# Chunk 0's lead-in in another order, loads placed among the row loads, and side work at other steps

**Profiler page.** The page is one execution under the profiler, slowest core; times in us unless marked ns, Lnnn a source line. Parts: engine busy times, 40 slices in busy tenths (PEclk is TensorE's granted clock), DMA queues, the critical chain, the costliest instruction groups (busy, mean ns, idle before and its releaser), DMA issues. The chain is left out here.

```text
span 416.6 us, 4183 instructions
## 1 busy us (share of the span) xinstructions
PE 310.7 (75%) x1119; PEld 164.7 (40%) x1119; DVE 309.5 (74%) x474; ACT 238.8 (57%) x514; POOL 285.0 (68%) x235
## 2 busy tenths in 40 slices
PE   3639676799797798889788899486976789606980
PEld 1414222344343353234364336142444446306970
DVE  2325788398979599988999989999576798732760
ACT  3377999359787348899339886356816410101430
POOL 2125688989878999897989977877920326540575
PEclk9887989589998899999989899699998955555995
DMA  5384589948545424543415655245300076239311
GB/s 175 99 336 129 148 210 203 279 133 198 172 120 145 158 94 158 176 148 125 151 51 168 152 176 127 51 95 133 88 13 2 6 256 276 95 114 289 117 41 36
DMA packets 39785, 58.78 MB, mean 141 GB/s; under 512 B 3692, under 2 KB 24377, under 8 KB 39506
## 3 DMA queue, kind: packets, MB, share of 16 engines
q1 hardware_dynamic: 38098, 54.31, 44.3%
q0 software_dynamic: 1664, 4.20, 2.8%
HBM read 49.03 MB, written 9.74 MB: 141 GB/s over the span
## 5 line engine op out<-in xcount | busy, mean ns | idle before, releaser
L554 POOL TENSOR_TENSOR arena<-arena 128x1024 f32<-128x1024 f32 (+1 forms) x80 | 153.5, 1937 | 15.3 <-DMA arena<-bc_rows 9.0
L1344 PE MATMUL ps<-arena,consts 128*128 128x512 f32 x256 | 130.9, 649 | 24.7 <-DVE arena L989 24.7
L978 DVE TENSOR_TENSOR_SCAN ps<-ps,arena 128x1024 f32<-128x1024 f32 (+1 forms) x60 | 111.7, 1861 | 9.7 <-ACT ps L788 6.4
L788 ACT ACTIVATE ps<-arena,neg_a 128x510 f32<-128x510 f32 (+1 forms) x160 | 89.0, 588 | 5.0 <-DVE arena L978 4.0
L1344 PEld LDWEIGHTS ps<-arena,consts 128*128 128x128 f32 x256 | 49.0, 203 | 90.8 <-issue 48.8
L989 DVE TENSOR_TENSOR arena<-ps,arena 128x1024 f32<-128x1024 f32 (+1 forms) x60 | 60.5, 1008 | 6.1 <-PE ps L1344 1.6
L565 POOL TENSOR_TENSOR arena<-arena 128x1024 f32<-128x1024 f32 (+1 forms) x20 | 38.4, 1920 | 21.0 <-DVE arena L978 10.8
L624 ACT ACT_TABLE_LOAD x37 | 47.5, 1283 | 1.4 <-PEq L1556 0.7
L978 DVE TENSOR_TENSOR_SCAN arena<-ps,arena 128x1024 f32<-128x1024 f32 (+1 forms) x20 | 37.1, 1856 | 6.7 <-ACT ps L788 6.7
L1248 PE MATMUL ps<-h_t,w_conv 128*128 128x512 f32 (+7 forms) x80 | 34.0, 581 | 5.6 <-DVE w_conv L921 3.4
L785 ACT ACTIVATE ps<-consts 128x4 f32<-128x4 f32 (+1 forms) x58 | 9.9, 170 | 45.8 <-DVE arena L989 39.4
(11 more groups left out here) (163 smaller groups left out, 446.2 us busy)
## 6 DMA issues: line engine op xcount, KB each, us to landing
arena<-bc_rows SPq DMA_DIRECT2D x48, 512.0 KB, 4.9
arena<-bc_rows SPq DMA_DIRECT2D x32, 256.0 KB, 4.9
arena<-in_w_e SPq DMA_DIRECT2D x2, 2048.0 KB, 11.0
xe_rows<-base SPq DMA_DIRECT2D x20, 192.5 KB, 5.8
arena<-xe_rows SPq DMA_DIRECT2D x5, 514.0 KB, 7.5
mod_b<-mod_rows SPq DMA_DIRECT2D x3, 768.0 KB, 7.3
arena<-xe_rows SPq DMA_DIRECT2D x5, 256.0 KB, 5.9
pay<-mod_rows SPq DMA_DIRECT2D x8, 128.0 KB, 5.9
```

Of the source, the lines that this page charges most:

```text
L554: nc.gpsimd.tensor_tensor(drive[:, k % DRIVES, 0:NH * w].rearrange("p (h t) -> p h t", h=NH), du[:, c % 2, :, 0:w], rows[:, k % ROWS, 0:1, ...
L788: nc.scalar.activation(to[:, :, 1:T], delta[:, c % 2, j, 0:w].rearrange("p (b t) -> p b t", t=T)[:, :, 1:T], ACT.Exp, scale=neg_a[:, j, n_ ...
L978: v.tensor_tensor_scan(to[:, 0:n], decay[k % 2][:, 0:n], drive[:, k % DRIVES, 0:n], 0.0, ALU.mult, ALU.add).then_inc(S["scanned"], 1)
L1344: ins = mm(ysum[:, a:a + CH], ident, src[:, a:a + CH], start=False, stop=(k % STEPS == STEPS - 1), skip_group_check=True)
```

**Timings so far.**

| what | before |
|---|---|
| time, median of 3 (range) | 419.35 us (419.23 to 419.95) |
| the profiled execution | 418.47 us |
| its span | 416.6 us |
| busy: PE, DVE, ACT, POOL | 310.7, 309.5, 238.8, 285.0 us |
| first scan step starts | 38.31 us |
| first scan step of chunk 1 starts | 82.16 us |
| last scan step starts | 304.16 us |

**Computes.**

```python
mod = (silu(c) @ wmod).reshape(8, 6, 1, -1)
sa, ca, ga, sb, cb, gb = mod[:, 0], ..., mod[:, 5]      # ga, gb kept away from 0
h = layernorm(x) * (1 + ca) + sa
# in attn: rmsnorm, in_proj, conv of 4 taps, silu -> u; dbc = u @ x_proj.T; delta = softplus(...)
def step(s, inp):
    dA_t, dBu_t, C_t = inp
    s = dA_t * s + dBu_t
    return s, einsum('bdn,bn->bd', s, C_t)
# y = (ys + u * D) * silu(z); out_proj; residual; rmsnorm; MLP with gelu
x = x + ga * attn(h, ...)
h = layernorm(x) * (1 + cb) + sb
x = x + gb * moe(h, ...)   # gate, top-1, top-k by expert with a cap, MLP of the expert, scatter
```

**Change tried.** The schedule table gets other numbers nearly everywhere. In the head, the scaling of the convolution's taps goes ahead of the modulation on VectorE, and chunk 1's projections (XM, Z, HT, RMSA) go behind the start of the scan. `HEAD = 3`: the first layer norm's standardising of chunks 1 and 2, like that of chunk 0, is done on VectorE (`standardise`) and no longer on ScalarE (`ln_standard`). The first step size, `DEL_V`, becomes a stage of the table. The loads of the modulation rows, of later chunks' tokens and of the MLP weights, until now issued one after the other ahead of the row loads, become stages of the DMA queue. The residual of chunk 0 (`RES_V`) goes from 15.82 to 16.24, behind the scan of step 16.

```diff
+MOD_ORDER = (1, 0, 2, 3, 4)
+HEAD = 3
 AT = {
-    "LN_V": (-88.01, -44.06, -22.08, 3.74, 21.24),
-    "LNA_V": (-77.02, -33.07, -11.09, 8.24, 25.74),
+    "LN_V": (-88.01, -44.06, -11.09, 5.32, 15.24),
+    "LNA_V": (-77.02, -33.07, 5.16, 8.24, 31.62),
...
-    "Y_V": (15.66, 31.82, 48.24, 65.74, 79.521),
-    "RES_V": (15.82, 32.74, 48.82, 69.32, 79.563),
+    "Y_V": (15.74, 31.86, 47.82, 65.74, 79.521),
+    "RES_V": (16.24, 32.74, 48.66, 68.66, 79.563),
...
-    "SQ_A": (-89.11, -44.6, 5.327, 16.49, 37.245),
-    "RMSA_A": (-79.22, -24.83, 15.49, 27.327, 44.735),
-    "HT_A": (-69.33, -14.93, 17.49, 28.653, 48.49),
-    "SILU0_A": (-64.38, 1.327, 20.327, 37.49, 52.327),
-    "SILU1_A": (-49.55, 1.653, 20.653, 37.735, 52.653),
-    "SZ0_A": (-59.44, 3.49, 21.327, 39.327, 54.327),
-    "SZ1_A": (-39.66, 8.49, 21.653, 39.653, 54.653),
+    "SQ_A": (-85.81, -6.69, 6.817, 17.49, 34.49),
+    "RMSA_A": (-79.22, 0.49, 15.49, 29.245, 47.653),
+    "HT_A": (-66.03, 1.49, 16.49, 31.653, 48.327),
+    "SILU0_A": (-59.44, 6.163, 20.245, 36.327, 52.245),
+    "SILU1_A": (-52.85, 6.327, 20.735, 36.653, 52.735),
+    "SZ0_A": (-46.25, 6.49, 22.327, 38.327, 54.327),
+    "SZ1_A": (-39.66, 8.653, 22.653, 38.653, 54.653),
...
-    "XM0_T": (-77.81, -21.29, 15.588, 32.49, 48.49),
-    "XM1_T": (-70.74, -14.23, 15.784, 33.49, 48.735),
-    "Z0_T": (-63.68, -7.16, 17.49, 36.327, 50.49),
-    "Z1_T": (-56.61, 4.49, 18.49, 36.653, 51.49),
+    "XM0_T": (-72.03, 0.49, 16.327, 32.327, 50.196),
+    "XM1_T": (-63.04, 2.245, 16.653, 32.653, 50.392),
+    "Z0_T": (-54.05, 2.49, 17.327, 33.327, 50.588),
+    "Z1_T": (-45.05, 2.735, 17.653, 33.653, 50.784),
...
-    "NEGA_A": (-84.16,),
-    "MOD_V": (-66.03,),
-    "TAPS_V": (-55.04,),
+    "NEGA_A": (-92.41,),
+    "MOD_V": (-55.04,),
+    "TAPS_V": (-66.03,),
...
-    "LNS_A": (-94.06, -54.49, -9.99, 7.49, 26.245),
+    "LNS_A": (6.653, 7.245, 7.49, 7.735, 31.327),
+    "DEL_V": (-22.08,),
+    "MODB_S": (-59.44, 27.49, 4.49, 6.49, 30.49),
+    "XLD_S": (-79.22, -19.88, 9.653),
+    "WM_S": (9.327,),
 }
...
-            for c in range(NC):
+            def load_modulation(i):
+                c = MOD_ORDER[i]
                 b = batches(c)
                 n = b.stop - b.start
                 sp.dma_start(mod_b[:, b, :], mod_dram[b, :].unsqueeze(0).to_broadcast([P, n, 6 * D])).then_inc(S["ld_mod_b"][c], 16)
-            for c in range(2, NC):
+            def load_tokens(i):
+                c = i + 2
                 sp.dma_start(x[:, chunk(c), :], a["x"][:, chunk(c), :]).then_inc(S["ld_x"][c], 16)
...
             def ln_apply(k):
                 hk = stream_of(k)
-                if k:
-                    dve.wait_ge(S["ln_std"], k)
+                if k >= HEAD:
+                    dve.wait_ge(S["ln_std"], k + 1 - HEAD)
                 else:
-                    dve.wait_ge(S["ln_var"], 1)
-                    dve.wait_ge(S["ln_rstd"], 1)
+                    dve.wait_ge(S["ln_var"], k + 1)
+                    dve.wait_ge(S["ln_rstd"], k + 1)
                     standardise(0, x[:, chunk(k), :], hk, TILES[k])
+                if k == 0:
...
```

More of the change, by code:

```diff
@@ L51 @@
 AT = {
-    "LN_V": (-88.01, -44.06, -22.08, 3.74, 21.24),
-    "LNA_V": (-77.02, -33.07, -11.09, 8.24, 25.74),
-    "DELTA_P": (7.327, 12.49, 29.327, 45.327, 61.327),
-    "DU_P": (4.653, 13.49, 29.653, 45.653, 61.653),
-    "Y_V": (15.66, 31.82, 48.24, 65.74, 79.521),
-    "RES_V": (15.82, 32.74, 48.82, 69.32, 79.563),
-    "STREAM_V": (25.24, 47.74, 62.24, 79.24, 79.646),
-    "LN2A_V": (27.24, 48.66, 69.16, 79.542, 79.709),
-    "LG_V": (31.66, 54.24, 76.24, 79.583, 79.813),
+    "LN_V": (-88.01, -44.06, -11.09, 5.32, 15.24),
+    "LNA_V": (-77.02, -33.07, 5.16, 8.24, 31.62),
+    "DELTA_P": (-56.61, 11.49, 29.327, 45.327, 60.49),
+    "DU_P": (7.653, 13.49, 29.653, 45.653, 61.49),
+    "Y_V": (15.74, 31.86, 47.82, 65.74, 79.521),
+    "RES_V": (16.24, 32.74, 48.66, 68.66, 79.563),
+    "STREAM_V": (25.74, 47.66, 60.74, 79.24, 79.646),
+    "LN2A_V": (29.24, 48.82, 68.82, 79.542, 79.709),
+    "LG_V": (31.74, 54.24, 76.24, 79.583, 79.813),
     "R_CHOOSE_V": (79.604,),
@@ L63 @@
     "R_VALUES_V": (79.667,),
-    "R_CMP_V": (79.688, 79.73, 79.75, 79.792, 79.855, 79.897),
-    "R_CHOOSE2_V": (79.876,),
+    "R_CMP_V": (79.688, 79.73, 79.75, 79.792, 79.855, 79.876),
+    "R_CHOOSE2_V": (79.897,),
     "R_RANK_V": (79.771, 79.834, 79.938),
@@ L68 @@
     "R_VALUES2_V": (79.959,),
-    "SQ_A": (-89.11, -44.6, 5.327, 16.49, 37.245),
-    "RMSA_A": (-79.22, -24.83, 15.49, 27.327, 44.735),
-    "HT_A": (-69.33, -14.93, 17.49, 28.653, 48.49),
-    "SILU0_A": (-64.38, 1.327, 20.327, 37.49, 52.327),
-    "SILU1_A": (-49.55, 1.653, 20.653, 37.735, 52.653),
-    "SZ0_A": (-59.44, 3.49, 21.327, 39.327, 54.327),
-    "SZ1_A": (-39.66, 8.49, 21.653, 39.653, 54.653),
[L76 to L87, removed]
+    "SQ_A": (-85.81, -6.69, 6.817, 17.49, 34.49),
[5 more added lines that the diff above has]
+    "SZ1_A": (-39.66, 8.653, 22.653, 38.653, 54.653),
+    "DBC_A": (-33.07, 8.327, 23.49, 40.653, 56.327),
+    "DP0_A": (-26.47, 10.327, 26.49, 46.327, 61.49),
+    "DP1_A": (-19.88, 10.653, 29.49, 46.653, 62.327),
+    "SOFT_A": (-13.29, 11.49, 30.327, 47.327, 62.653),
+    "SQ2_A": (20.49, 35.49, 49.49, 69.49, 79.123),
+    "RMS2A_A": (21.49, 40.327, 52.49, 71.49, 79.245),
+    "H2T_A": (25.163, 41.327, 56.653, 74.49, 79.306),
+    "GELU0_A": (25.327, 41.653, 57.196, 76.196, 79.429),
+    "GELU1_A": (25.49, 44.245, 57.392, 76.392, 79.49),
+    "GELU2_A": (25.653, 44.49, 57.588, 76.588, 79.551),
+    "GELU3_A": (25.817, 44.735, 57.784, 76.784, 79.612),
+    "HMT_A": (30.653, 51.49, 72.49, 79.184, 79.796),
     "R_EXP_A": (79.368,),
@@ L91 @@
     "R_ROWS2_A": (79.919,),
-    "TR_T": (-84.87, -28.36, 12.49, 26.49, 47.245),
-    "XM0_T": (-77.81, -21.29, 15.588, 32.49, 48.49),
-    "XM1_T": (-70.74, -14.23, 15.784, 33.49, 48.735),
-    "Z0_T": (-63.68, -7.16, 17.49, 36.327, 50.49),
-    "Z1_T": (-56.61, 4.49, 18.49, 36.653, 51.49),
[L97 to L109, removed]
@@ L110 @@
-    "LG_T": (30.49, 52.49, 74.817, 79.157, 79.706),
+    "TR_T": (-81.02, -9.09, 13.49, 29.49, 47.245),
+    "XM0_T": (-72.03, 0.49, 16.327, 32.327, 50.196),
+    "XM1_T": (-63.04, 2.245, 16.653, 32.653, 50.392),
+    "Z0_T": (-54.05, 2.49, 17.327, 33.327, 50.588),
+    "Z1_T": (-45.05, 2.735, 17.653, 33.653, 50.784),
+    "XP_T": (-36.06, 4.49, 20.327, 36.327, 52.49),
+    "DT0_T": (-27.07, 6.327, 23.858, 43.327, 58.327),
+    "DT1_T": (-18.08, 6.653, 24.49, 43.653, 58.653),
+    "OP0_T": (15.327, 31.327, 47.49, 66.327, 79.039),
@@ new lines @@
+    "OP1_T": (15.653, 31.653, 47.735, 66.653, 79.078),
+    "TR2_T": (20.653, 36.653, 52.735, 70.653, 79.196),
+    "UP0_T": (23.122, 38.49, 54.327, 73.196, 79.235),
+    "UP1_T": (23.245, 40.327, 54.653, 73.392, 79.274),
+    "UP2_T": (23.367, 40.653, 55.327, 73.588, 79.314),
+    "UP3_T": (23.49, 41.49, 55.653, 73.784, 79.353),
+    "DOWN0_T": (23.613, 45.327, 57.327, 75.327, 79.392),
+    "DOWN1_T": (23.735, 45.653, 57.653, 75.653, 79.431),
+    "TR3_T": (28.49, 48.49, 70.327, 79.118, 79.588),
@@ L111 @@
+    "LG_T": (30.49, 52.245, 74.49, 79.157, 79.706),
     "R_TR_T": (79.47,),
-    "R_VAL_T": (79.51, 79.549, 79.627, 79.745, 79.823, 79.862),
-    "R_BEF_T": (79.588, 79.784, 79.902),
+    "R_VAL_T": (79.51, 79.549, 79.666, 79.745, 79.823, 79.862),
+    "R_BEF_T": (79.627, 79.784, 79.902),
     "R_TR2_T": (79.941,),
[L115 to L123, removed]
-    "NEGA_A": (-84.16,),
-    "MOD_V": (-66.03,),
-    "TAPS_V": (-55.04,),
-    "MOD_T": (-91.94,),
-    "DIAG_P": (-14.23,),
-    "LNS_A": (-94.06, -54.49, -9.99, 7.49, 26.245),
-    "LN2S_A": (27.653, 49.49, 66.49, 79.061, 79.735),
+    "LN_P": (-84.87, -28.36, 1.49, 5.49, 23.49),
@@ new lines @@
+    "RMS_P": (-70.74, -14.23, 7.327, 19.653, 39.49),
+    "RMS2_P": (19.327, 36.49, 48.49, 68.49, 79.196),
+    "LN2_P": (25.49, 47.49, 63.49, 78.49, 79.392),
+    "STAY_P": (44.49, 55.49, 76.49, 79.588, 79.784),
+    "BC_S": (-39.66, 14.49, 27.245, 46.49, 62.49),
+    "BASE_S": (57.49, 70.49, 79.245, 79.49, 79.735),
+    "GATE_S": (24.49, 27.735, 29.49, 76.49, 78.49),
+    "MOD_A": (-72.63,),
+    "NEGA_A": (-92.41,),
+    "MOD_V": (-55.04,),
+    "TAPS_V": (-66.03,),
+    "MOD_T": (-90.01,),
@@ L131 @@
+    "DIAG_P": (-42.49,),
+    "LNS_A": (6.653, 7.245, 7.49, 7.735, 31.327),
+    "LN2S_A": (29.735, 48.653, 67.49, 79.061, 79.735),
+    "DEL_V": (-22.08,),
+    "MODB_S": (-59.44, 27.49, 4.49, 6.49, 30.49),
+    "XLD_S": (-79.22, -19.88, 9.653),
+    "WM_S": (9.327,),
 }
@@ L376, in _, with load_weights @@
                 sp.dma_start(mod_b[:, b, :], mod_dram[b, :].unsqueeze(0).to_broadcast([P, n, 6 * D])).then_inc(S["ld_mod_b"][c], 16)
-            for c in range(2, NC):
+            def load_tokens(i):
+                c = i + 2
                 sp.dma_start(x[:, chunk(c), :], a["x"][:, chunk(c), :]).then_inc(S["ld_x"][c], 16)
[L379 to L383, removed]
```

(18 more changed lines are left out.)

**After the run.** New time over old: 0.983, so faster.

The changed kernel took 413.11 us (median of 4 executions, 409.77 to 414.88), beside 419.61 us for the kernel before: a ratio of 0.983, 95% interval 0.980 to 0.986. Measured once more, beside other runs of the kernel before, it took 413.07 us, 0.984 (0.980 to 0.987). A ratio here is of the executions within 1.5% of the fastest of their kernel, while medians and ranges take all of them, so a ratio need not be the quotient of the medians. The profiled execution took 414.88 us, 3.6 us less than the profiled one of before; its span is 413.1 us.

What follows compares the result with a forecast made beforehand. The prediction took chunk 0's chain through ScalarE to set the first scan at 38.31 us. It summed 6 (head) + 2 (end of chunk 0) - 1.5 (chunk 0's steps) = 6.5 us gained, giving 412.8 us, between 407.5 and 417.8.

Steps and rivals of the forecast that it cites:

- The first scan about 6 us earlier, near 32 us: Head: earlier taps, two standardisings off ScalarE and chunk 1's root scaling and copy leaving bring the first scan 6 us earlier.
- the taps ahead of the modulation: Head: taps no longer scaled behind the modulation save 2 us of ScalarE's 4.67 us wait for the convolution's matmuls.
- The moved loads as a cost: Chunk 0's steps: later loads move in beside chunk 1's projections, where the DMA engines are 0.90 busy; counted against the gain.
- 2 us at the end of chunk 0: End of chunk 0: residual behind the scan of step 16 covers VectorE's 2.19 us output projection wait, gaining about 2 us.
- 1.5 us lost in chunk 0's steps: Chunk 0's steps: projections and loads moved onto busy ScalarE and DMA engines, partly repaid by fewer function switches, cost 1.5 us.
- The slower case: Chunk 0's steps: row loads queue, TensorE stands at chunk 1's z projection; 8 us or more lost, about 421 us; slower 0.09.
- The later chunks unchanged on balance: Later chunks, where VectorE scans nearly without a break, and the tail: counted as unchanged on balance.

**Why the prediction was right.**

The time was forecast as 412.8 us, between 407.5 and 417.8, and measured as 413.11 and 413.07 us. The main cause is the new lead-in together with its loads, which brings the first scan to 31.94 us from 38.31 in the profiles. With all that stands ahead of step 15.4 taken from the changed kernel (two loads a little earlier, so that the old later stages find them) and all the rest as before, the ratio to the kernel before is 0.978 (0.971 to 0.984); with all the rest alone it is 1.003 (0.998 to 1.007). The forecast was right in its largest term; of the other terms the signs came out, but not for the reasons given.

**The first scan about 6 us earlier, near 32 us.** Right in size: 6.37 us. The order on the engines shortened the chain of the step's input by 8.5 us (ready at 28.40 us for 36.92), 2.5 us more than forecast. Not all of it reached the scan: in the kernel before GpSimd's first drive followed the input by 0.08 us, now it follows by 2.24 us, because GpSimd works at chunk 1's root until 29.61 us and then waits 1.04 us for the rows. The close fit has some luck in it: with the same head and the old later numbers one profile had the first scan at 29.07 us; the convolution's sixteen matmuls took 3.67 us there, for 5.75 in the changed kernel.

For the taps ahead of the modulation 2 us were put. With the taps alone put back the convolution starts 1.7 us and the first scan 0.96 us later. Yet that kernel took 418.48 us, 0.997 of before (0.993 to 1.001): most of the gain is gone, though its profile reaches the last scan as early as the changed kernel's (300.28 us for 300.40). The rest is lost in the tail, 116.5 us for 112.7, with a granted clock of 0.50 for 0.83 from 310 to 320 us. So an early first scan alone did not suffice for the time. The lower clock is not that profile's alone (median over the span 0.858 in ten executions, for 0.87 in eight of the changed kernel), but what links it to the taps stays open, and the changed kernel was not timed on that chip.

**The moved loads as a cost.** This is the step that was wrong. The prediction knew them only as a burden on chunk 0's steps. They are half of the condition for the gain: with the loads alone put back into the head the step's input is ready at 25.76 us, but the write of chunk 0's B and C rows stands behind 4.4 MB of loads, and the loads that wait for it are issued 8.4 us after it instead of 1.5; the first scan is at 38.05 us and the time 1.005 of before (1.000 to 1.010). With the loads alone moved in the kernel before the write lands in 1.5 us and the time is 1.002 (0.998 to 1.006), because the drive then waits 6.75 us for the step's input. Two chains meet at the first drive, and only the two changes together move it. In the kernel before both ended near 37 us: the input at 36.92, and the rows at about 36.9 by an estimate (first spread load issued at 31.32 us; with the loads put back, issued at 31.15, the drive could start at 36.76). There the drive's wait ended at VectorE's work, so one reading of the profile named one chain; the second could be seen only in the DMA queue's issues, 27.90 us for the write and 31.32 us for the first spread load. The Trainium skill says, in "DMA: Bandwidth & Descriptors", section "Queues, rings and completion order", that on each DMA engine the descriptors are consumed in ring order; by that rule a small write behind megabytes on the same queue waits for them. The trace agrees: 1.5 us where the 1 MB issued ahead of the write had landed, 8.4 us behind 4.4 MB.

**2 us at the end of chunk 0.** Measured 2.34 us from step 15 to step 16 (9.16 to 6.82), but the reason given, the residual behind the scan of step 16, is not what gained it. With the new lead-in and the residual at its old place the stretch took 6.89 us, and with the loads alone moved in the kernel before 6.45 us. What differs is TensorE's granted clock: 0.51 in this stretch of the kernel before, near the level of 1.2 GHz, and 0.97, 0.96 and 1.00 in the other three. The four sums that VectorE waits for took 3.78 us for 1.98, and the output projection's eight matmuls 2.05 us for 1.13, 2.7 us together. TensorE's timeline, before and after:

```profile
75.06 3.78 PE L1344 MATMUL ps<-arena,consts 128*128 128x512 f32 x4 [0.79 <-DVE arena L989]
```

```profile
71.67 1.98 PE L1358 MATMUL ps<-arena,consts 128*128 128x512 f32 x4 [0.57 <-DVE arena L1002]
```

The wait for the output projection is covered, as forecast, but a wait of 1.55 us for the drive stands in its place. That this term came out at 2 us is luck. The kernel before was profiled once, so it is not seen whether its clock is low there in every execution.

**1.5 us lost in chunk 0's steps.** Measured 2.53 us (step 0 to step 15: 37.22 us for 34.69), and the payer is another engine than told. The prediction put the loss on ScalarE and the DMA engines; ScalarE's busy time in these steps fell, 29.61 us for 31.95. VectorE's rose by 3.25 us (30.92 for 27.67), and its idle time fell from 7.02 to 6.30. The added work is chunk 2's norm, which the kernel before had in the head and the changed kernel does on VectorE behind the scan of step 5, 3.4 us in three groups of instructions, of which the first and the last are:

```profile
42.00 1.09 DVE L901 TENSOR_SCALAR h<-x,mv,rs 128x128 f32<-128x128 f32 x4
...
43.84 1.64 DVE L930 TENSOR_TENSOR h<-h,mod_b 128x512 f32<-128x512 f32 x1
```

GpSimd's waits for rows rose too (6.3 us for 3.1), but with the loads put back into the head the steps took no less, 38.29 us. The slower case, 8 us or more lost to queuing row loads, did not come.

**The later chunks unchanged on balance.** Off by 2.4 us in the profile (224.42 us for 222.00 from step 16 to step 79). With the new lead-in and the old later numbers the same stretch took 220.81 us, so the trace gives the new later order a price of 3.6 us. It lies in VectorE's busy time, 201.46 us for 197.66; its idle time is the same (22.96 and 23.15 us). Two instructions make up for all of it: the modulations in chunk 0's second norm and in chunk 4's first one took 2.47 and 2.46 us for 0.43 and 0.42, and both started just after a GpSimd drive had. GpSimd and VectorE in the changed kernel, and then the first of the two instructions in the kernel with the old later numbers:

```profile
125.71 2.52 POOL L566 TENSOR_TENSOR arena<-arena 128x1024 f32<-128x1024 f32 x1 [0.46 <-DMA arena<-bc_rows]
126.05 2.47 DVE L973 TENSOR_TENSOR pay<-pay,mod_b 128x256 f32<-128x256 f32 x1
```

```profile
119.81 0.43 DVE L973 TENSOR_TENSOR pay<-pay,mod_b 128x256 f32<-128x256 f32 x1
```

With the new later order behind the old head the two take 2.55 and 2.46 us as well, but VectorE is idle for only 19.42 us there, and the stretch takes 221.54 us. The times of the two kernels with the new lead-in overlap, so this price is the traces', not the times'.

The sum came out because errors cancelled: the profiled pair gained 3.5 us, less than the 6.5 forecast, 2.3 of it from the clock at the end of chunk 0, which the prediction did not reckon with, while the difference between the medians is 6.5 us. Where the other executions won the 3 us isn't shown.

**What to carry to other kernels.**

Before an order is changed for the sake of the first dependent step, list every chain that ends in it, the DMA queue's included, and read each one's end from its own rows; the wait's releaser names only the last. A small write that a later load depends on should meet a short queue: bulk loads that are needed tens of microseconds later belong behind it. Before a shorter stretch is credited to the new order, its granted clock before and after has to be compared. When parts of a schedule table are mixed, each load's number has to be compared with the number of its first reader, or the experiment measures a wait of its own.

**What the runs showed of the hardware.**

The same sixteen convolution matmuls of chunk 0, of the same shapes, took 5.75 us in the changed kernel's profile and 3.67 us in the one with the loads in the head, although the granted clock from 15 to 20 us is given as 1.00 in both. These 2.1 us, with a start 0.6 us earlier (13.53 us for 14.10), are the 2.6 us by which the step's input came apart in the two (28.40 and 25.76 us). In the slower one three or four matmuls run in each microsecond until 18.5 us and seven in the next; in the faster one it is five or six from the start. Three or four is also the pace of the kernel before from 16 to 18 us, where the granted clock is 0.50. Why it appears under a clock given as 1.00 is not shown.

In the tail, four matmuls of 128x512 took 1.98 us in one profile and 3.78 in another that came there within 0.12 us of the same time. In the stretch from 310 to 320 us the granted clock was 0.83 in the first and 0.50 in the second, the 1.2 GHz level, and the stretch up to the routing was 3.6 us longer. At the end of chunk 0 the same four sums took 1.98 us at a granted clock of 0.97 and 3.78 us at 0.51. The Trainium skill says, in "TensorE: Matmul & The Clock Gate", section "What's actually happening", that the number of matmuls met at the lower clock varies from run to run of the same kernel. The tail does not show it: the two profiles there are of two kernels, and the changed kernel, profiled twice, had 0.83 both times.

A VectorE operation of 128x256 took 0.43 us with GpSimd idle beside it and 2.47 us when it started 0.34 us into a GpSimd drive of 2.52 us; it ended 0.29 us after the drive (128.52 and 128.23 us). With the new later order behind the old head it took 2.55 us and ended 0.29 us after a drive again (133.01 and 132.72 us). In these two profiles it ran as if it had waited for the drive's end.
